# First layer's Fourier transforms split by sample class and by parity of the bin

## The diff under test

The forward transform is done in four classes of samples (n modulo 4) instead of two, with the even bins of a branch in rows 0 to 56 and the odd bins in rows 64 to 119 of one tile; ScalarE copies two of the classes out of PSUM, VectorE forms sums and differences, and GpSimd two further sums. The inverse runs over even bins and odd bins apart, each a matmul on 64 rows into a bank of its own, and VectorE joins the two by a sum and a difference, while ScalarE copies one of them out first. The program now has 32 forward matmuls of the 64 it had, and 32 inverse matmuls, each on 64 rows of the array where there were 32 on 112. The constants for the transforms are smaller (0.9 MB and 0.5 MB for 1.6 MB and 0.8 MB), and those of the inverse are loaded ahead of the bias strips instead of behind the first three. On VectorE and ScalarE, strips 0 to 2 of the bias tables are handled behind both masks and behind the two reductions of `x_t` instead of after the second half transform. The inverse of branch 1 stands behind the first branch's products on ScalarE as before, and now on VectorE too. The function `grow` is the same on each engine. Outside `front` and the function that computes the constants nothing changes.

```diff
@@ -111,7 +111,9 @@
         strip_rounded, strip_split, high_copied = sem("strip_rounded"), sem("strip_split"), sem("high_copied")
         block = ctx.enter_context(nc.Block())
 
-        TABLES_AFTER_HALF = {1: (0, 1, 2)}
+        FIRST_TABLES = (0, 1, 2)
+        class_bank = lambda e, im: (2, 4, 0, 6)[e] + im
+        rec_bank = lambda r, it: (RB, (IB, MB)[r])[it]
         TABLES_BEFORE_PRODUCT = {(0, 0): (3, 4, 5), (0, 5): (6,), (0, 6): (7,), (0, 7): (8,),
                                  (1, 1): (9,), (1, 2): (10,), (1, 3): (11,), (1, 7): (12,)}
...
-            half = lambda t, e: a[t].rearrange("(k p e) c -> e p k c", p=KT, e=2)[e]
+            one_class = lambda t, e: a[t].rearrange("(k p e) c -> e p k c", p=KT, e=4)[e]
 
             line = a["bias_by_distance"]
             sp.dma_start(quarter[:], bass.AP(line.tensor, line.offset, [[1, H], [1, W]])).then_inc(quarter_in, 16)
             sp.dma_start(mirror[:], a["mirror"]).then_inc(quarter_in, 16)
-            sp.dma_start(samples[:, 0, 1], half("z_h", 1)).then_inc(odd_in, 16)
-            sp.dma_start(dft[:, 1], a["dft_odd"].rearrange("(k p) c -> p k c", p=KT)).then_inc(odd_in, 16)
-            sp.dma_start(samples[:, 0, 0], half("z_h", 0)).then_inc(even_in, 16)
-            sp.dma_start(dft[:, 0], a["dft_even"].rearrange("(k p) c -> p k c", p=KT)).then_inc(even_in, 16)
-            sp.dma_start(flags[:], a["flags"]).then_inc(thr_in, 16)
+            for e in (3, 1, 2, 0):
+                sp.dma_start(samples[:, 0, e], one_class("z_h", e)).then_inc(class_in[0][e], 16)
+                sp.dma_start(dft[:, e], a["dft"][e].rearrange("(k p) i c -> p k i c", p=KT)).then_inc(class_in[0][e], 16)
+            sp.dma_start(barred[:], a["barred"]).then_inc(thr_in, 16)
             for r, n in enumerate(("L0_conv_param_h", "param_w_by_group")):
-                sp.dma_start(thr[:, r, :], a[n].partition_broadcast(KT)).then_inc(thr_in, 16)
-            for e in range(2):
-                sp.dma_start(samples[:, 1, e], half("z_w", e)).then_inc(second_in, 16)
+                sp.dma_start(threshold[:, r, :], a[n].partition_broadcast(128)).then_inc(thr_in, 16)
+            for e in (3, 1, 2, 0):
+                sp.dma_start(samples[:, 1, e], one_class("z_w", e)).then_inc(class_in[1][e], 16)
+            sp.dma_start(inv[:], a["inv"]).then_inc(inv_in, 16)
 
 
             sp.wait_ge(plane_copied, 2)
@@ -147,7 +149,6 @@
             sp.wait_ge(planes_kept, BW * 16)
             load_strips(sp, scr, near, GROUPS_OF_STRIPS[0], near_in)
 
-            sp.dma_start(inv[:], a["inv"].rearrange("(k p) c -> p k c", p=KT)).then_inc(inv_in, 16)
             sp.dma_start(mlp_t[:], a["mlp_h1_t"].rearrange("(k p) c -> p k c", p=KT)).then_inc(mlp_in[0], 16)
             sp.dma_start(w["ident"][:], a["ident"]).then_inc(small_in, 16)
             sp.dma_start(w["x_t"][:], a["x_t"]).then_inc(xt_in, 16)
...
@@ -182,6 +183,11 @@
 
             pool.wait_ge(wo_clear, 1)
 
+            for r in range(2):
+                pool.wait_ge(parted, 4 * r + 4)
+                for im in range(2):
+                    nc.gpsimd.tensor_tensor(y[r][:, im, :], plus[2 + im][:], plus[im][:], ALU.add).then_inc(lows, 1)
+
             for strips in GROUPS_OF_STRIPS:
                 for r in strips:
...
@@ -196,37 +202,41 @@
 
         @block.tensor
         def _(pe):
-            def forward(n):
-                r, jt = divmod(n, 2)
-                for odd_half in (1, 0):
-                    for im in range(2):
-                        if n:
-
-                            pe.wait_ge(odd_copied if odd_half else split, 2 * (n - 1) + im + 1)
-                        c0 = im * Q + jt * KT
-                        for k in range(NK):
-                            last = nc.tensor.matmul(ps[0:KT, 2 * (1 - odd_half) + im, 0:HALF], dft[:, odd_half, k, c0:c0 + KT],
-                                                    samples[:, r, odd_half, k, :], start=k == 0, stop=k == NK - 1)
-                        last.then_inc(odd_ready if odd_half else even_ready, 1)
-                    if n == 0 and odd_half:
-                        pe.wait_ge(even_in, 32)
+            def forward(r):
+
+                for i in range(4):
+                    im, pair = i % 2, ((3, 1), (2, 0))[i // 2]
+                    for e in pair:
+                        if im == 0:
+                            pe.wait_ge(class_in[r][e], 16 if r else 32)
+                        if r:
+                            pe.wait_ge(other_copied if e >= 2 else parted, i + 1)
+                        for k in range(2):
+                            last = nc.tensor.matmul(ps[:, class_bank(e, im), 0:HALF], dft[:, e, k, im, :], samples[:, r, e, k, :],
+                                                    start=k == 0, stop=k == 1)
+                        last.then_inc(spectra, 1)
 
             def recover(r):
                 pe.wait_ge(y_ready, 4 * (r + 1))
-                for it in range(NK):
-                    n = r * NK + it
-                    if n >= 2:
-                        pe.wait_ge(rec_copied, n - 1)
-                    for k in range(NK):
-                        last = nc.tensor.matmul(ps[0:KT, RB + n % 2, 0:HALF], inv[:, k, it * KT:(it + 1) * KT], y[r][:, k, :],
-                                                start=k == 0, stop=k == NK - 1)
-                    last.then_inc(rec_ready, 1)
+                if r == 0:
+                    pe.wait_ge(parted, 6)
+                else:
+                    pe.wait_ge(sums_mixed, 1)
+                    pe.wait_ge(x_mixed, NB)
+                for it in range(2):
+                    for k in range(4):
+                        for odd in range(2):
+                            rows = slice(odd * GP, odd * GP + GP)
+                            last = nc.tensor.matmul(ps[0:KT, rec_bank(r, it) + odd, 0:HALF], inv[rows, k, it * KT:(it + 1) * KT],
+                                                    y[r][rows, k, :], start=k == 0, stop=k == 3)
+                            if k == 3:
+                                last.then_inc(rec_ready, 1)
 
             def grow(r, i):
                 n, hf, pair = r * 8 + i, i // 4, i % 4
...
@@ -279,14 +289,10 @@
             nc.tensor.matmul(ps[0:W, IB, 0:DIAG], quarter[:], mirror[:], start=True, stop=True).then_inc(plane_ready, 1)
             pe.wait_ge(plane_copied, 1)
             nc.tensor.matmul(ps[0:DIAG, IB + 1, 0:DIAG], half_plane[:], mirror[:], start=True, stop=True).then_inc(plane_ready, 1)
-            pe.wait_ge(odd_in, 32)
+            pe.wait_ge(plane_copied, 2)
             forward(0)
             forward(1)
-            pe.wait_ge(second_in, 32)
-            forward(2)
-            forward(3)
             pe.wait_ge(inv_in, 16)
-            pe.wait_ge(plane_copied, 2)
...
@@ -305,35 +311,36 @@
 
         @block.scalar
         def _(act):
-            def spectrum(n):
-                for im in range(2):
-                    act.wait_ge(odd_ready, 2 * n + im + 1)
-                    if n:
-
-                        act.wait_ge(y_ready, 2 * n)
-                    nc.scalar.copy(odd[im][:], ps[0:KT, im, 0:HALF]).then_inc(odd_copied, 1)
-                for im in range(2):
-                    act.wait_ge(split, 2 * n + im + 1)
-                    nc.scalar.activation(odd[im][:], high[im][:], ACT.Square).then_inc(squared, 1)
+            def copy_others(r):
+                for i in range(4):
+                    n, e = 4 * r + i, 3 - i // 2
+                    act.wait_ge(spectra, 2 * n + 1)
+                    if n >= 2:
+                        act.wait_ge(parted, n - 1)
+                    nc.scalar.copy(other[i % 2][:], ps[:, class_bank(e, i % 2), 0:HALF]).then_inc(other_copied, 1)
+
+            def square(r):
+                for i, (of, into) in enumerate(((minus[2], minus[1]), (minus[3], minus[0]), (plus[2], plus[0]), (plus[3], plus[1]))):
+                    act.wait_ge(highs, 4 * r + i + 1)
+                    nc.scalar.activation(into[:], of[:], ACT.Square).then_inc(squared, 1)
 
             def recover(r):
-                if r:
-                    act.wait_ge(inv_ready, 8)
-                else:
...
@@ -357,11 +364,16 @@
             nc.scalar.copy(half_plane[:], ps[0:W, IB, 0:DIAG]).then_inc(plane_copied, 1)
             act.wait_ge(plane_ready, 2)
             nc.scalar.copy(plane[:], ps[0:DIAG, IB + 1, 0:DIAG]).then_inc(plane_copied, 1)
-            for n in range(4):
-                spectrum(n)
-                tables(TABLES_AFTER_HALF.get(n, ()))
+            copy_others(0)
+            square(0)
+            copy_others(1)
             for r in range(2):
-                recover(r)
+                if r == 0:
+                    recover(0)
+                    square(1)
+                    tables(FIRST_TABLES)
+                else:
+                    recover(1)
                 for i in range(8):
                     tables(TABLES_BEFORE_PRODUCT.get((r, i), ()))
                     if r == 0:
...
```

(158 more changed lines are left out.)

2 lines of the change are left out of this document (added).

## The program it belongs to

```python
def _spectral_branch(z, param, mlp_w):
    freq = jnp.fft.rfft(z, axis=-1)
    low, high = (freq[..., :COF], freq[..., COF:])
    mask = jnp.where(jnp.abs(high) >= param[..., None], 1.0, 0.0)
    rec = jnp.fft.irfft(jnp.concatenate([low, high * mask], axis=-1), axis=-1)
    rec = rec[..., ::2]
    return z + jnp.einsum('bli,oi->blo', rec, mlp_w)
# h1: x regrouped by columns, w1: x regrouped by rows; each through _spectral_branch
c = jnp.einsum('bhwc,oc->bhwo', x, mlp_c_w)
a = jnp.einsum('bwc,oc->bwo', h1.mean(axis=1), reweight_h_w)[:, None, :, :]
b = jnp.einsum('bhc,oc->bho', w1.mean(axis=2), reweight_w_w)[:, :, None, :]
return h1 * b + w1 * a + c * (a + b)
```

```python
scores = jnp.einsum('bhqd,bhkd->bhqk', q, k) / jnp.sqrt(jnp.float32(d_k))
scores = scores + _spatial_bias_matrix(spatial_bias, H, W)[None, None]
attn = jax.nn.softmax(scores, axis=-1)
ctx = jnp.einsum('bhqk,bhkd->bhqd', attn, v)
```

## Where the time went without the edit

| | |
|---|---|
| time, median of 3 runs | 1224.84 us (1221.16 to 1225.69) |
| the profiled execution's own time | 1218.56 us |
| its span on the slowest core (the profile's) | 1216.6 us |
| PE (TensorE) busy | 1137.8 us, 94% |
| DVE (VectorE) busy | 947.1 us, 78% |
| ACT (ScalarE) busy | 710.0 us, 58% |
| POOL (GpSimd) busy | 113.5 us, 9% |
| mean granted clock of TensorE, by core | 0.980 to 0.986 |

### Profiler output for the unedited kernel

How to read it: one execution, slowest core, us unless ns; L and a number is a source line. 1 busy time by engine, 2 the same in 40 slices (tenths; PEclk the granted TensorE clock), 3 DMA queues, 4 the chain that set the end, 5 groups by cost and what they waited for, 6 DMA issues and landing times.

```text
span 1216.6 us, 60233 instructions; the slowest of 8 cores (1207.7 to 1216.6 us)
## 1 busy us (share of the span) xinstructions
PE 1137.8 (94%) x25691; PEld 473.6 (39%) x25691; DVE 947.1 (78%) x3132; ACT 710.0 (58%) x1509; POOL 113.5 (9%) x117
## 2 busy tenths in 40 slices
PE   5897986999999999999999999999999999999995
PEld 2343442334334343434343433334343433434332
DVE  1584467999889898989898888988888898888213
ACT  1132123317777776767676777776666667666772
POOL 0122235300000000000000000000101010010210
PEclk9999798999999999999999999999999999999998
DMA  8734514610000000000000000000000001000000
GB/s 180 146 101 79 118 44 134 176 34 4 4 20 4 20 5 12 12 12 11 12 12 12 12 4 20 4 20 4 19 12 19 12 8 24 4 19 4 19 11 9
DMA packets 34464, 41.85 MB, mean 34 GB/s; under 512 B 8513, under 2 KB 30710, under 8 KB 34070
## 3 DMA queue, kind: packets, MB, share of 16 engines
q1 hardware_dynamic: 32710, 33.50, 11.8%
q0 software_dynamic: 736, 2.77, 1.1%
q10 hardware_dynamic: 752, 1.74, 0.7%
HBM read 26.63 MB, written 8.58 MB: 29 GB/s over the span
## 4 chain that ended last, share of the span: by engine, by line
PE 74%; DVE 4%; issue 4%; ACT 2%; POOL 0%; ACTq 0%; DVEq 0%
PE l_ps L948 25%; PE l_ps L871 14%; PE l_ps L886 11%; PE l_ps L911 10%; PE l_ps L899 10%; PE l_ps L985 1%; DVE neg_max L1107 1%; ACT branch_rows L1061 1%; DVE summed L1095 1%; PE l_ps L959 1%; PE l_ps L974 1%; PE l_ps L978 1%; ACT ctx_raw L1069 1%; PE l_ps L975 1%; DVE partial L1095 1%
## 5 line engine op out<-in xcount | busy, mean ns | idle before, releaser
L1095 DVE CUSTOM_DVE_ANT_0 summed<-l_ps,max_bias 128x448 f16<-128x448 f32 x1372 | 789.6, 622 | 91.6 <-PE l_ps L871 87.2
L1061 ACT ACTIVATE branch_rows<-l_ps 128x448 f32<-128x448 f32 x1372 | 641.5, 548 | 274.5 <-PE l_ps L911 274.0
L948 PE MATMUL l_ps<-branch_rows,v 128*32 128x448 f32 x2800 | 336.1, 551 | 10.4 <-ACT ctx_raw L1069 10.2
L871 PE MATMUL l_ps<-ks,qs 64*32 64x448 f16 x5488 | 276.7, 355 | 9.0 <-DVE partial L1095 8.8
L886 PE MATMUL l_ps<-bias,id 64*32 64x448 f16 x5488 | 257.5, 350 | 5.9 <-ACT branch_rows L1061 5.8
L911 PE MATMUL l_ps<-neg_rows,pick 64*32 64x448 f16 x5488 | 261.7, 349 | 0.3 <-issue 0.3
L899 PE MATMUL l_ps<-qs,ks 64*32 64x448 f16 x5488 | 258.1, 349 | 0.0
L871 PEld LDWEIGHTS l_ps<-ks,qs 64*32 64x32 f16 x5488 | 106.9, 90 | 302.4 <-DVE partial L1095 246.3
L1095 DVE DVE_READ_ACCUMULATOR2_ANT partial<- 128x1 f32 x1372 | 113.9, 83 | 0.0
L948 PEld LDWEIGHTS l_ps<-branch_rows,v 128*32 128x32 f32 x2800 | 55.3, 108 | 141.4 <-ACT branch_rows L1061 104.9
L886 PEld LDWEIGHTS l_ps<-bias,id 64*32 64x32 f16 x5488 | 80.6, 91 | 65.3 <-ACT branch_rows L1061 41.7
(11 more groups left out here) (118 smaller groups left out, 486.1 us busy)
## 6 DMA issues: line engine op xcount, KB each, us to landing
stacks_scratch<-ctx SPq DMA_DIRECT2D x28, 224.0 KB, 2.6
near<-planes_scratch SPq DMA_DIRECT2D x64, 78.0 KB
qs<-stacks_scratch SPq DMA_DIRECT2D x28, 112.0 KB, 2.7
recip<-inverse_scratch SPq DMA_DIRECT2D x52, 56.0 KB, 2.1
bias<-bias POOLq DMA_DIRECT2D x8, 312.0 KB, 7.4
samples<-in_z_h SPq DMA_DIRECT2D x2, 784.0 KB, 11.2
samples<-in_z_w SPq DMA_DIRECT2D x2, 784.0 KB, 19.1
mlp_t<-in_mlp_h_t SPq DMA_DIRECT2D x1, 1568.0 KB, 21.2
```

Of the source, the lines that this page charges most:

```text
L871: last = nc.tensor.matmul(ps[32 * quarter:32 * quarter + 32, bank, 0:CH], qs[n % XB][part, pair, first:first + 32], ks[g][part, pair, keys ...
L948: last = nc.tensor.matmul(ps[32 * j:32 * j + 32, CB, 0:CH], v[:, v0:v0 + 32], p[unit % PB][:], start=t == 0, stop=t == KTILES - 1, skip_gr ...
L1061: nc.scalar.activation(p[unit % PB][:], ps[:, bank_of(unit), 0:CH], ACT.Exp).then_inc(exp_done, 1)
L1095: nc.vector.tensor_tensor_reduce(summed[unit % 2][:], ps[:, AB + unit % MAXIMA, 0:CH], bias.rearrange("p s t -> p (s t)"), 1.0, LOWEST, AL ...
```

## Measured

The kernel now needs 1.2% more time.

The changed kernel takes 1241.19 us in the median of 3 runs (1231.55 to 1242.52), where the kernel before takes 1224.84 us. The ratio is 1.0125 with an interval of 1.0072 to 1.0178: slower, with 16.3 us between the medians. In the two longer executions of the changed kernel two cores of one die (4 and 5) ended last, at a mean granted clock of 0.935 to 0.939 where every core of its shortest had 0.958 to 0.962, so a part of these 16.3 us is not the change's. The two profiled executions took 1218.56 us before and 1231.55 us after, 13.0 us apart, which lies inside the interval.

The account below looks back on a forecast made before the run. TensorE bounds the first layer by busy time, but the bias strips' chain sets its end: 1224.8 + 14 = 1239 us, 8 in 10 between 1228 and 1246. Chances: faster by over 0.5% 0.12, within 0.5% 0.13, slower by over 0.5% 0.75.

Parts of the forecast that it names:

- 24 us for half of the forward matmuls: First layer, forward transform on TensorE: half the forward matmuls are gone, worth about 24 us.
- about 6 us for each inverse: First layer, inverse on TensorE: some 6 us saved per branch if its two row halves run side by side.
- this saving would be spent waiting for strips 3 to 5: First layer: all TensorE gains in the transforms goes in waiting for bias strips; the end comes about 14 us later.
- strips 0 to 2 split: VectorE, first layer: reductions of x_t last to 73 us, then an 8 us split of three strips, to 81 us.
- strips 3 to 5 at ScalarE: Load in the first layer: asked for only at 81 us, 17 to 22 us to landing, at about 100 to 101.
- strips 3 to 5 split: VectorE, first layer: 1 us first rounding and 8 us split after landing, at 109.5 us; before it was 95.2.
- 63.5 was forecast: Landing of x_t in the first layer: 63.5 us instead of 67.5, with about 1 MB less ahead of it.
- the delay of that split, 14 us, one for one to the end: First layer: each group waits for its load, so a later split of strips 3 to 5 moves the end equally, 14 us.
- The prediction's strongest way to the other side: First layer: x_t lands near 56 us, strips 3 to 5 load in 11 us, split ends at 93; kernel 1219 us.
- A loss inside the transforms by VectorE's longer sums: Experiments' rival, first-layer transforms: VectorE's longer sums and differences lose the time; ratio stays at 1.009 or more with strips moved back.
- TensorE's clock after its idle time: Experiments' rival, first layer: TensorE's lower clock after long idle loses the time; ratio stays at 1.009 or more with strips moved back.

## Review

### Why the prediction was right

**The main cause.** The changed kernel is slower because VectorE splits the first three strips of the bias tables behind the reductions of `x_t`, and the next three can only be requested after that. The same new transforms with that one block put back ahead of the reductions took 1215.8 us beside 1217.7 us of the kernel before, measured together with it (ratio 0.9985, 0.9971 to 0.9998). The old transforms with that block put behind the reductions took 1239.8 us (ratio 1.0175, 1.0139 to 1.0211). The change itself stands at 1.0125 (1.0072 to 1.0178). The first three strips were ready for VectorE at 58.9 us and were split at 75.7 to 83.7 us; in between VectorE waited 7.9 us for `x_t` and `chan_t` to land and then did 9.4 us of reductions. The next three strips were asked for at 83.7 us and there at 105.1 us.

**TensorE's work falls.** The prediction took off 24 us for half of the forward matmuls and about 6 us for each inverse. TensorE's busy time fell by 35.1 us, against a sum of 36, but the terms differ from those forecast. The forward transform gave 27.1 us (53.8 to 26.7). The inverse of branch 1 took 6.27 us for 12.19 us with the same number of matmuls, at a granted clock of 1.00 in both, so its two row halves did run side by side. The Trainium skill, "TensorEngine Tiling (Array Packing)", section "Theoretical Speedup", gives up to 2 times for a contraction of at most 64 rows; here it is 1.94 times, so the trace agrees. The inverse of branch 0 gave only 3.2 us: it took 8.97 us, as the granted clock was 0.52 for the first 5.7 us of it, after TensorE had been idle for 4.5 us.

**The end is set by the strips.** The prediction said that this saving would be spent waiting for strips 3 to 5. The table has its steps in us, as forecast and as measured in the two profiled executions, on the slowest core and on the mean of the eight cores.

| | forecast | slowest core | mean of the eight |
|---|---|---|---|
| strips 0 to 2 split | 81 | 83.7 | 81.1 |
| strips 3 to 5 at ScalarE | 100 to 101 | 105.1 | 101.2 |
| strips 3 to 5 split | 109.5 | 114.0 | 110.1 |
| the same in the kernel before | 95.2 | 95.2 | 95.4 |

TensorE meanwhile stood idle for 32.2 us in one piece on the slowest core. There `x_t` landed at 66.0 us, where 63.5 was forecast, and the load of strips 3 to 5 took 21.5 us.

**The delay reaches the end.** The prediction added the delay of that split, 14 us, one for one to the end. The table follows it, in us later than in the kernel before.

| later by | slowest core | mean of the eight |
|---|---|---|
| strips 3 to 5 split | 18.8 | 14.7 |
| strip 6 at ScalarE | 17.4 | 13.8 |
| strips 6 to 8 split | 17.4 | 13.9 |
| strip 9 at ScalarE | 12.7 | 12.5 |
| second layer begins | 13.1 | 13.6 |

On the mean of the cores 13.6 of 14.7 us arrive, so the step held. On the slowest core only 13.1 of 18.8 us do, mostly because its load of strips 9 to 11 had taken 26.6 us in the kernel before and took 21.8 us in the changed one. That is a spread from core to core more than an effect of the change: the other seven cores of the kernel before took 21.3 to 25.8 us for it, all eight of the changed one 20.5 to 23.9 us. What lengthens it on some cores stays open. That core had issued the load of the second branch's weights 0.2 us behind the strips and the others 2.1 to 2.8 us ahead, but with the block put back a core that issued the weights 2.8 us ahead still took 26.6 us for the strips.

**What of the number was luck.** The forecast of 14 us compares with 13.0 us between the two profiled executions and with 16.3 us between the medians. That the median of 1241 us lies within 2 us of the predicted 1239 us is in part luck: the three executions of the changed kernel spread over 11 us (1231.55 to 1242.52). On single cores the second layer began 9.8 to 17.2 us later.

**The rivals.** The prediction's strongest way to the other side had `x_t` land near 56 us and the load of strips 3 to 5 take 11 us. `x_t` landed at 66.0 us on the slowest core, and that load took 17.1 to 21.5 us over the eight cores. A loss inside the transforms by VectorE's longer sums would have stayed with the block put back, and it did not. TensorE's clock after its idle time costs little either way: the third product, right behind that time, took 6.22 us where it took 4.93 us before, and 6.30 us with the block put back. A loss in the second layer is ruled out by its length, 1030.0 us in both profiles. With a second tile for the strips, so that each load is asked for one group earlier, the changed kernel took 1207.6 us (ratio 0.9917, 0.9890 to 0.9944) with its order of work untouched. The same tile in the kernel before gave 1210.1 us (0.9939, 0.9915 to 0.9962). So even where no load of strips holds anything up, 35 us less work on TensorE are worth about 2.5 us, a difference within the two intervals; on the mean of the eight cores the second layer begins 4.1 us earlier. Part of the saving goes in a wait of 16.2 us at the third product, for VectorE's splits of six strips, and part in one of 5.8 us until the second branch's weights land.

### What to carry to other kernels

Where a tile is refilled only after its last reader, the instruction that frees it belongs as early in the order as its data allow: moving it behind 7.9 us of waiting and 9.4 us of other work that could have run during the load cost the kernel more than 35 us less work on TensorE brought it. Before shortening a busy engine, follow one slow chain of request, load, use and next request through the stage, and check at each link what the change does to the moment of the request. Before the slowest core's trace is read for a cause, look at the same link on the other cores: here one load took 20.5 to 26.6 us from core to core, beside an effect of 13 to 15 us. The Trainium skill, "Perfetto Trace Analysis", section "Optimization Strategy", says to look in the gaps of the engine for what blocks it and to make those dependencies start sooner. Here the brackets "<-DMA near<-planes_scratch" on ScalarE, 8.8 us in the kernel before, pointed at the chain ahead of any change.

### What the runs showed of the hardware

A load of three strips (16 DMAs of 78 KB, 1.28 MB) took 21.5 us from the last split to ScalarE's first reading of it on the slowest core, while hardly any engine of the core computed. Over the eight cores the same load took 17.1 to 21.5 us, and 17.3 to 23.2 us in the two kernels in which only the place of the block was moved. On the slowest core that is 59 GB/s for the strips' bytes (1.28 million bytes in 21.5 us). The four stretches from 85 to 105 us show 55 to 129 GB/s, 1.9 MB in all, as GpSimd's two copies of 312 KB each between halves of the bias table run there too. From 55 to 60 us the DMAs of the same core moved 282 GB/s. What holds the load of the strips to its rate was not tried.

VectorE was held up while GpSimd worked. The timelines of DVE and of POOL of the changed kernel, where the sums of the two engines meet:

```profile
25.75 0.62 DVE L412 TENSOR_TENSOR y<-minus 128x448 f32<-128x448 f32 x1
26.30 1.55 DVE L413 TENSOR_TENSOR minus<-minus 128x448 f32<-128x448 f32 x1
27.77 1.55 DVE L414 TENSOR_TENSOR y<-minus 128x448 f32<-128x448 f32 x1
29.25 0.61 DVE L415 TENSOR_TENSOR minus<-minus 128x448 f32<-128x448 f32 x1
...
25.87 2.97 POOL L189 TENSOR_TENSOR y<-plus 128x448 f32<-128x448 f32 x2 [24.82 <-DVE minus L410]
```

A sum or difference of this shape takes VectorE 0.6 us with GpSimd idle, and 1.55 us while GpSimd adds. The Trainium skill, "SBUF — State Buffer", section "SBUF: two separate sides", says that a GpSimd operation that reads SBUF and a VectorE operation with two SBUF inputs take one pair of ports exclusively, and that the one that comes second blocks until the first is over. The trace agrees with it: only the two VectorE operations that run beside GpSimd's are longer. This cost VectorE some 1.9 us in each branch, and none of it reached the end, as VectorE then waited 7.9 us for `x_t` and `chan_t`.
